# Attention projection moved from a closing stage into the opening of the experts, with expert rows added to the output by scatters

**Profile.** How to read it: one execution, slowest core, us unless ns; L and a number is a source line. 1 busy time by engine, 2 the same in 40 slices (tenths; PEclk the granted TensorE clock), 3 DMA queues, 4 the chain that set the end, 5 groups by cost and what they waited for, 6 DMA issues and landing times. The chain is left out here.

```text
span 4192.8 us, 85826 instructions
## 1 busy us (share of the span) xinstructions
PE 3806.2 (91%) x25410; PEld 2810.5 (67%) x25410; DVE 2746.8 (66%) x7247; ACT 2792.2 (67%) x6309; POOL 2094.7 (50%) x3037
## 2 busy tenths in 40 slices
PE   3479999999999999999999999649999999998977
PEld 3346777777777777777777777436776776776757
DVE  5646777777777777777777777546756756755521
ACT  2357777777777777777777777535665665666632
POOL 1106767767767767767767767523213213215220
PEclk8679999999999999999999999869999999999989
DMA  4371000000000000000000000056566566556546
GB/s 114 117 194 43 23 23 18 25 21 22 23 20 23 21 24 19 21 25 18 25 21 22 23 20 23 26 193 208 177 197 205 179 198 196 186 181 199 182 138 202
DMA packets 368348, 376.55 MB, mean 90 GB/s; under 512 B 37856, under 2 KB 326736, under 8 KB 368208
## 3 DMA queue, kind: packets, MB, share of 16 engines
q1 hardware_dynamic: 348352, 350.52, 27.4%
q0 software_dynamic: 10240, 22.04, 1.5%
q10 hardware_dynamic: 9616, 2.31, 0.3%
HBM read 286.37 MB, written 88.41 MB: 89 GB/s over the span
## 5 line engine op out<-in xcount | busy, mean ns | idle before, releaser
L1347 PE MATMUL psum<-at_qk 128*128 128x256 f32 (+1 forms) x2048 | 914.0, 528 | 6.8
L1085 DVE TENSOR_REDUCE at_nmax<-psum 128x2 f32<-128x256 f32 (+1 forms) x1024 | 562.0, 549 | 516.5 <-PE psum L1349 516.5
L1206 ACT ACTIVATE at_high<-psum 128x256 f16<-128x256 f32 (+1 forms) x1024 | 512.7, 501 | 370.6 <-PE psum L1364 370.6
L1197 ACT ACTIVATE at_prob<-psum,at_nmax 128x128 f32<-128x128 f32 (+1 forms) x2048 | 750.6, 426 | 2.9 <-DVE at_nmax L1085 2.8
L1093 DVE SCALAR_TENSOR_TENSOR at_low<-psum,at_high 128x256 f16<-128x256 f32 (+1 forms) x1024 | 566.7, 553 | 90.7 <-ACT at_high L1206 43.8
L1364 PEld LDWEIGHTS psum<-eye,at_prob 128*128 128x128 f32 x3072 | 367.6, 141 | 229.6 <-issue 126.9
L1364 PE MATMUL psum<-eye,at_prob 128*128 128x128 f32 x3072 | 502.8, 273 | 0.0
L1026 POOL TENSOR_TENSOR at_k_sin<-at_k_tok,sin 128x128 f32<-128x128 f32 x256 | 116.6, 456 | 759.9 <-ACT at_k_tok L1211 759.9
L1757 POOL DMA_INDIRECT d_rows<-stage,mo_idx x256 | 261.4, 1021 | 284.0 <-DVE mo_idx L2032 194.5
L1817 ACT ACTIVATE mo_yT<-psum,mo_wf 128x512 f32<-128x512 f32 x168 | 115.8, 689 | 398.4 <-PE psum L2187 398.4
L1380 PE MATMUL psum<-at_vals,at_high 128*128 128x99 bf16 x3072 | 370.5, 210 | 1.9 <-DVE at_low L1093 1.9
(11 more groups left out here) (288 smaller groups left out, 9675.7 us busy)
## 6 DMA issues: line engine op xcount, KB each, us to landing
mo_wr<-d_w SPq DMA_DIRECT2D x168, 768.0 KB, 4.2
mo_row<-d_rows SPq DMA_DIRECT2D x104, 272.0 KB, 4.4
mo_wf<-d_w SPq DMA_DIRECT2D x168, 132.0 KB, 4.3
stage<-d_rows SPq DMA_DIRECT2D x8, 2176.0 KB, 11.0
d_o<-at_o SPq DMA_DIRECT2D x128, 128.0 KB, 1.9
fi_o<-d_o SPq DMA_DIRECT2D x16, 1024.0 KB, 5.8
d_w<-mo_parts SPq DMA_DIRECT2D x16, 768.0 KB, 6.2
d_vs<-se_vals SPq DMA_DIRECT2D x8, 1056.0 KB, 6.5
```

The lines of the kernel that those rows point to most:

```text
L1085: nc.vector.tensor_reduce(nmax[:, u, :], S[u % 2][:, 0:2 * unit_keys(u)].rearrange("p (a k) -> p a k", a=2), AX.X, ALU.max, negate=True).t ...
L1197: last = nc.scalar.activation(prob[:, u % 2, k * n:(k + 1) * n], S[u % 2][:, k * n:(k + 1) * n], ACT.Exp, bias=nmax[:, u, k:k + 1])
L1206: nc.scalar.activation(high[:, u % 2, 0:n], PT[u % 2][:, 0:n], ACT.Copy, scale=WEIGHT_SCALE).then_inc(high_ready, 1)
L1347: nc.tensor.matmul(out, qk[:, h, t * P:(t + 1) * P], qk[:, base:base + h + 2:h + 1, 0:n], start=True, stop=False)
```

**Starting point.**

| what | before |
|---|---|
| time, median of 3 | 4197.65 us |
| the profiled execution's own time | 4194.82 us |
| its span | 4192.8 us |
| TensorE busy in the span | 3806.2 us (91%) |
| VectorE / ScalarE / GpSimd busy | 66% / 67% / 50% |
| mean granted TensorE clock | 0.958 |
| moved by DMA | 376.55 MB, mean 90 GB/s |

**Computes.**

```python
xn = _layernorm(x, axis=-1)
x = x + attention(xn) + experts(xn)

# the end of the attention: 16 heads of 32 values each, projected back
out = out.transpose(0, 2, 1, 3).reshape(B, T, N_HEAD * V_HEAD)
return out @ w_proj                      # [8192, 512] @ [512, 128]

# one layer of experts: the best 2 of 4 experts for each token
comb = jnp.einsum('bsk,bske->bse', vals, jax.nn.one_hot(idx, E, dtype=x.dtype))
return jnp.einsum('bse,ebsh->bsh', comb, expert_out)
```

**Patch.**

`finish` and `d_y` are dropped. The projection of the 16 chunks now runs at the start of `experts`, before the first slot; its result plus `x` is stored to the output, and the last two phases' scatters add the expert rows to the output in place (`compute_op=ALU.add`). The four weight preparations of the first layer stand between the chunks (`JOIN_PREPARE`), and the first expert chunk's normalisation and transpose at chunk 13 (`TURN_AT`). The small loads, the first expert weights, `w_proj` and the first four chunks of `d_o` are issued by the attention's queue program; their tiles live through both stages. In the routing of the first phase, shares and classes are computed ahead of the wait for GpSimd's power instead of behind it. A chunk's tokens are spread tile by tile over the partitions, so a transfer's pieces are 2 KB of `d_o` and 512 bytes of `x` and of the output.

```diff
+KT = HEADS * VD // P
+OB = 4
+JOIN_PREPARE = {0: (0, 1), 2: (2,), 4: (3,)}
+TURN_AT = 13
 # attention, queue program
+            sp.dma_start(st.table[:], a["c_table"]).then_inc(state_in, 16)
...
+            sp.dma_start(st.w_p[:], a["w_proj"].rearrange("(k p) c -> p k c", p=P)).then_inc(state_in, 16)
+            for w in range(2):
+                sp.dma_start(st.w1_raw[w][:], a["w1"][0, w]).then_inc(st.raw_in[w], 16)
...
             quads(sp, body)
             store(NQ - 1)
+            for k in range(OB):
+                sp.wait_ge(o_out, 16 * QUADS * (CHUNK // HALVES) * (k + 1))
+                sp.dma_start(st.o_tok[k][:], st.o_chunks[k]).then_inc(st.o_in[k], 16)
 # experts
+    x_chunks = a["x"].rearrange("b n c -> (b n) c").rearrange("(g t p) c -> g p t c", p=P, t=CHUNK)
+    out_chunks = out_rows.rearrange("(g t p) c -> g p t c", p=P, t=CHUNK)
 # GpSimd
-                        nc.gpsimd.indirect_dma_start(d_y.rearrange("t p c -> (t p) c"),
+                        nc.gpsimd.indirect_dma_start(out_rows,
                                                      bass.IndirectOffsetOnAxis(home[g][:, t:t + 1], 0),
-                                                     stage[g][:, t, 0:C], None).then_inc(y_out, 16)
+                                                     stage[g][:, t, 0:C], None, compute_op=ALU.add)\
+                            .then_inc(y_out, 16)
...
+            for k in range(2):
+                pool.wait_ge(join_out[k], 16 * (NCH // 2))
             for m in range(NPHASES - 2, NPHASES):
                 send_home(m)
 # ScalarE
+            def load_x(c):
+                wait(act, joined_ready, c - 2)
+                act.dma_start(x_tok[c % 3][:], x_chunks[c]).then_inc(x_in[c % 3], 16)
+            def turn_o(c):
+                for t in range(CHUNK):
+                    act.wait_ge(turned_ps, c * CHUNK + t + 1)
+                    nc.scalar.activation(oT[:, t % 2].rearrange("p k n -> p (k n)"), OT[t % 2],
+                                         ACT.Copy).then_inc(o_turned, 1)
+                if c + OB < NCH:
+                    act.dma_start(o_tok[c % OB][:], st.o_chunks[c + OB]).then_inc(st.o_in[c % OB], 16)
+                if c >= 1:
+                    store_joined(c - 1)
+                if c + 2 < NCH:
+                    load_x(c + 2)
+            def store_joined(c):
+                act.wait_ge(joined_ready, c + 1)
+                act.dma_start(out_chunks[c], joined[c % 2][:]).then_inc(join_out[c % 2], 16)
...
-            for w in range(EXPERTS):
-                prepare(w)
-            turned(0)
+            for c in range(NCH):
+                turn_o(c)
+                for w in JOIN_PREPARE.get(c, ()):
+                    prepare(w)
+                if c == TURN_AT:
+                    turned(0)
+            store_joined(NCH - 1)
 # VectorE
+            def join(c):
+                dve.wait_ge(joined_ps, 2 * (c + 1))
+                dve.wait_ge(x_in[c % 3], 16 * (c // 3 + 1))
+                wait(dve, join_out[c % 2], 16 * (c // 2))
+                nc.vector.tensor_tensor(joined[c % 2][:], JOIN[c % 2].rearrange("p (t c) -> p t c", c=C),
+                                        x_tok[c % 3][:], ALU.add).then_inc(joined_ready, 1)
...
+            route_shares(0)
+            route_classes(0)
             dve.wait_ge(rstd_ready, 1)
...
-            route_shares(0)
-            route_classes(0)
             route_places(0)
             route_needs(0)
             route_plan(0)
             dve.wait_ge(rows_turned, 2)
-            for w in range(EXPERTS):
-                prepare(w)
-            norm(0)
-            turned_low(0)
-            norm(1)
+            for c in range(NCH):
+                join(c)
+                for w in JOIN_PREPARE.get(c, ()):
+                    prepare(w)
+                if c + 1 == TURN_AT:
+                    norm(0)
+                if c == TURN_AT:
+                    turned_low(0)
+                    norm(1)
 # TensorE
+            def turn_tile(c, t):
+                for k in range(KT):
+                    last = nc.tensor.transpose(OT[t % 2][:, k * P:(k + 1) * P],
+                                               o_tok[c % OB][:, t, k * P:(k + 1) * P], st.eye[:])
+                last.then_inc(turned_ps, 1)
+            def project(c):
+                pe.wait_ge(st.o_in[c % OB], 16 * (c // OB + 1))
+                wait(pe, o_turned, c * CHUNK - 1)
+                turn_tile(c, 0)
+                for t in range(CHUNK):
+                    if t + 1 < CHUNK:
+                        wait(pe, o_turned, c * CHUNK + t)
+                        turn_tile(c, t + 1)
+                    pe.wait_ge(o_turned, c * CHUNK + t + 1)
+                    if t == 0:
+                        wait(pe, joined_ready, c - 1)
+                    for k in range(KT):
+                        last = nc.tensor.matmul(JOIN[c % 2][:, t * C:(t + 1) * C], oT[:, t % 2, k, :],
+                                                w_p[:, k, :], start=(k == 0), stop=(k == KT - 1))
+                    if t % 2 == 1:
+                        last.then_inc(joined_ps, 1)
...
-            count(0)
-            pe.wait_ge(rows_turned, 2)
-            for w in range(EXPERTS):
-                offsets(w)
-            turn(0)
+            for c in range(NCH):
+                project(c)
+                if c == 0:
+                    count(0)
+                    pe.wait_ge(rows_turned, 2)
+                for w in JOIN_PREPARE.get(c, ()):
+                    offsets(w)
+                if c == TURN_AT:
+                    turn(0)
+            pe.wait_ge(joined_ready, NCH)
...
-def finish(nc, a, st, out, ctx):
...
-        experts(nc, a, st, ctx)
-        finish(nc, a, st, out, ctx)
+        experts(nc, a, st, out, ctx)
```

More of the change, by code:

```diff
@@ L74 @@
 PREPARE = [9, 12, 16, 19]
+KT = HEADS * VD // P
+OB = 4
+NSMALL = 9
+JOIN_PREPARE = {0: (0, 1), 2: (2,), 4: (3,)}
+TURN_AT = 13
 WEIGHT_SCALE = 2.0 ** 14
@@ L1013, in _ @@
                     .then_inc(state_in, 16)
+            LE = LAYERS * EXPERTS
+            sp.dma_start(st.table[:], a["c_table"]).then_inc(state_in, 16)
+            sp.dma_start(st.prefix32[:], a["c_prefix"]).then_inc(state_in, 16)
+            sp.dma_start(st.b1_rows[:], a["b1"].rearrange("l e (f p) -> (l e f) p", p=P)).then_inc(state_in, 16)
+            for k, name in enumerate(("ln_g", "ln_b", "b2")):
+                sp.dma_start(st.gb_rows[k * LE:(k + 1) * LE, :],
+                             a[name].rearrange("l e c -> (l e) c")).then_inc(state_in, 16)
+            sp.dma_start(st.rw[:], a["router_w"].rearrange("l h e -> h l e")).then_inc(state_in, 16)
+            sp.dma_start(st.rb[:], a["router_b"].rearrange("(o l) e -> o (l e)", o=1).to_broadcast([P, LE]))\
+                .then_inc(state_in, 16)
+            sp.dma_start(st.w_p[:], a["w_proj"].rearrange("(k p) c -> p k c", p=P)).then_inc(state_in, 16)
+            for w in range(2):
+                sp.dma_start(st.w1_raw[w][:], a["w1"][0, w]).then_inc(st.raw_in[w], 16)
+                sp.dma_start(st.w2_raw[w][:], a["w2"][0, w].rearrange("(f p) c -> p f c", p=P))\
+                    .then_inc(st.raw_in[w], 16)
             quads(sp, body)
             store(NQ - 1)
+            for k in range(OB):
+                sp.wait_ge(o_out, 16 * QUADS * (CHUNK // HALVES) * (k + 1))
+                sp.dma_start(st.o_tok[k][:], st.o_chunks[k]).then_inc(st.o_in[k], 16)
             sp.wait_ge(o_out, 16 * NQ)
-            sp.wait_ge(state_in, 32)
+            sp.wait_ge(state_in, 32 + 16 * NSMALL)
         @block.gpsimd
@@ L1436, in attention, with experts @@
     tmp.close()
-def experts(nc, a, st, ctx):
+def experts(nc, a, st, out, ctx):
     def sem(name):
@@ L1451, in experts @@
     stage, logits, mv = st.stage, st.logits, st.mv
-    b1_rows = sb("mo_b1_rows", [LE * FT, P])
-    gb_rows = sb("mo_gb_rows", [3 * LE, C])
+    table, prefix32, b1_rows, gb_rows, rw, rb = st.table, st.prefix32, st.b1_rows, st.gb_rows, st.rw, st.rb
+    w1_raw, w2_raw = st.w1_raw, st.w2_raw
+    o_tok, w_p = st.o_tok, st.w_p
     b1T = sb("mo_b1T", [P, LE * FT])
     gbT = sb("mo_gbT", [P, 3 * LE])
[L1456 to L1459, removed]
     parts = [sb(f"mo_parts{k}", [P, WPART], F32R) for k in range(2)]
@@ L1493, in experts @@
     prefix = sb("mo_prefix", [P, P], BF16)
-    prefix32 = sb("mo_prefix32", [P, P])
     allone = sb("mo_allone", [P, P], BF16)
@@ L1503, in experts @@
     home = [sb(f"mo_home{g}", [P, GTILES], I32) for g in range(2)]
-    table = sb("mo_table", [P, NTABLE])
     bounds = sb("mo_bounds", [P, CLASSES + 1])
@@ L1520, in experts @@
     plan = [sb(f"mo_plan{g}", [P, NPLAN], I32) for g in range(2)]
+    oT = sb("mo_oT", [P, 2, KT, P])
+    x_tok = [sb(f"mo_x_tok{k}", [P, CHUNK, C]) for k in range(3)]
+    joined = [sb(f"mo_joined{k}", [P, CHUNK, C]) for k in range(2)]
     U = st.bank[0:4]
+    OT = st.bank[0:2]
+    JOIN = st.bank[4:6]
     YT = st.bank[4]
@@ L1529, in experts @@
```

(66 more changed lines are left out.)

**Predicted.** The closing stage vanishes and the projection chunks bound the opening, with TensorE (near 2813) and transfers (2811) almost equal limits. Sum: 4197.65 - 144.5 + 34 + 4 = 4091 us, range 4072 to 4116.

**Effect.** The edit saved 2.6% of the run time.

The changed kernel takes 4087.91 us (median of 4 runs, 4084.97 to 4088.94) against 4195.97 us for the kernel before, timed beside it (median of 4): a ratio of 0.9742, 95% interval 0.9725 to 0.9759. The profiled span falls from 4192.8 to 4086.9 us, by 105.9 us.

The account below looks back on a forecast made before the run.

Parts of the forecast that it names:

- The closing stage goes: End of the kernel, from 4048.28 to 4192.8: nothing else runs there, so all 144.5 us go.
- The opening grows by 34 us: Opening of the experts: the sixteen projection chunks end it, first expert matmul at 2822, 34 us later than 2788.36.
- 94 us for the chunks: Opening, TensorE: sixteen projection chunks at 5.89 us each when data are there, starting near 2706.
- 5 us for a stop until the routing is done: Opening, TensorE: a stop of some 5 us until VectorE has finished routing.
- 8 us for weight offsets: Opening, TensorE: 8 us for the weight offsets, part of the sum that ends near 2813.
- 9 us for two limits that don't pack perfectly: Opening: TensorE ends near 2813, transfers at 2811; limits so close don't pack perfectly, so 2822 was taken.
- the ceiling of 316 GB/s: Opening, transfers: at most 316 GB/s, so about 35 MB take 112 us from 2699, to 2811.
- This gains nothing: Opening: early loads and reordered routing bring the first scatter some 15 us forward, without gain, since chunks end the opening.
- 4 us for additions at the end: Tail of the kernel: 4 us added because the scatters' additions read before they write.
- The way to a slower kernel: Last scatters: some 5.5 us each against 3.2; 64 run some 145 us past the experts, about 4235 us; slower 0.04.

Follow-up runs that it names:

- a run with the same opening code: The changed kernel with plain scatters of the expert rows to the output in place of adding ones; 4085.23 us, ratio 0.9747.

**Why the prediction was right in its sum and where its terms were off.**

**The closing stage goes: right, and the main cause of the result.** The prediction let all 144.5 us of the closing stage go, since nothing else ran beside it. Measured, the stretch from the last addition of expert rows to the end fell from 160.1 to 15.8 us, by 144.3. That the rest of the change is not the cause is shown by two runs. The early loads and the new routing order alone, with the closing stage kept, took 4179.49 us, with 14.9 us gained in the opening. And without the projection, but with everything else of the change, the kernel took 4040.00 us: the projection costs 47.9 us of time where it now stands. With the loads of x and the stores that came along (5.7 us), work that took 144.3 us alone takes 54 us in the opening. There was room: with the early loads alone, TensorE was busy in the opening for 9.0 us from 2700 to 2760, at a mean DMA share (busy share of the 16 DMA engines) of 0.44.

**The opening grows by 34 us: the mechanism right, the size 5 us short.** It was said that the sixteen chunks would end the opening, the first expert matmul coming at 2822; they do, at 2827.3, and the opening grew by 38.9 us. The prediction added up 94 us for the chunks, 5 us for a stop until the routing is done, 8 us for weight offsets and 9 us for two limits that don't pack perfectly. These terms missed in both directions:

- The first chunk began at 2703.8, not 2706, as its load was already on its way. The weight offsets kept TensorE busy for 4.8 us, not 8.
- The stop for the routing was taken as 5 us and measured 8.4. It is not the routing alone: the second expert's offsets wait for the first preparation, which waits for the routing. With the second preparation put behind chunk 1 the stop shrank to 1.3 us and a wait of 8.2 us for the third expert's weights took its place, so that no time was gained (4088.57 us).
- A chunk was taken as 5.89 us throughout, read in the closing stage where the granted clock of TensorE was 1.00 (4063 to 4070). Chunks 0, 1 and 3 took 8.5, 8.4 and 9.3 us, together 8.5 us more than that: TensorE had stood still ahead of or within each, and their mean granted clock was 0.63, 0.64 and 0.82. The prediction left the clock out.
- The 5.89 us held at the end, but from 2753 to 2793 a chunk took 6.7 at a clock of 1.00. The cause is not the one that was argued, transfers at their limit: the ceiling of 316 GB/s, worked out from 234 GB/s at a share of 0.74, was passed by windows of 373. It is ScalarE, which issues the 512-byte transfers of x and of the output, up to 2.45 us each, and copies TensorE's transposed tiles behind them. With four tokens to a partition, the same bytes in pieces four times as long, most issues took about 0.45 us and chunks 5.89 us, and the kernel 4082.22 us. Its opening was 7.7 us shorter, of which 4.8 us lie in chunks 5 to 15; the rest lies where a run with the same opening code was shorter too. Whether fewer pieces quicken the issue itself or empty the queues sooner, no run shows.

**"This gains nothing", of the early loads and the routing order: wrong.** The argument was that chunks end the opening, so that an earlier routing is idle gain. But chunk 1 stands behind the routing on TensorE, so the routing's end is the start of fifteen of the sixteen chunks. With that part undone and the projection kept in the opening, the kernel took 4105.36 us, and the opening 18.2 us more. That is more than the same part brought alone (14.9); the small loads, queued behind the four chunk loads, landed 12.6 us after the stage began in that run, against 8.2 us in the kernel before. The step that failed is to call something off the critical path because it doesn't end the stretch, without asking what in the order of the engine that does end it waits for it.

**4 us for additions at the end: too much.** No row stood behind this term. Adding scatters take GpSimd 1.55 us to issue, plain ones 0.96, and still the stretch from the last addition of expert rows to the end is 15.8 us against 15.6 with plain scatters, a kernel that took 4085.23 us. The way to a slower kernel, scatters of 5.5 us against a pace of 3.2, did not come: within a block of four, issues follow each other by 1.86 us, inside that pace, and the experts' stretch is 1243.8 us either way.

The terms of the forecast add up to 106.5 us less, and the profiled span fell by 105.9. That they agree to 0.6 us is luck: the opening's 5 us too little and the end's 4 us too much nearly cancelled. The term that carried the forecast, the 144 us, was not luck. Of the 3 us between 4091 and 4087.91, 1.7 are the time before, 4197.65 us then and 4195.97 us beside the changed kernel.

**What to carry to other kernels.**

Work that runs alone at the end costs its whole latency chain; put into a stretch where the engines wait for something else, it costs only what sticks out of that stretch, here 54 us for 144. A time read where the granted clock was 1.00 was too low here for work that followed a wait (5.89 against 8.4 us). Before an earlier input is called worthless, walk the program order of the engine that ends the stretch: what one instruction in its middle waits for delays all that follows. And an engine that feeds another one with copies is a poor place to issue transfers of many small pieces: look at how long the issues last when the DMA engines are busy all the time, and make the pieces longer.

**What the runs showed of the hardware that was not expected.**

- Behind waits of TensorE of 2.7 and 8.4 us the granted clock was 0.50 for the first microseconds of work (2703.8 to 2709, 2724.6 to 2730), and eight transposes took 1.97 and 1.95 us; at 1.00 they took 1.04.
- The issue of one 256 KB load on ScalarE's queue lasted from 0.41 to 2.44 us with pieces of 512 bytes, the long ones (1.7 us and more) while the DMA share stood above 1.0; with pieces of 2 KB it lasted 0.36 to 1.09 us.
- Mixed loads and stores of one core moved 373 GB/s over 20 us with the change, 382 GB/s with the longer pieces. The Trainium skill, "DMA: Bandwidth & Descriptors", section "Specifications", gives about 358 GB/s as the memory's limit for one core, as half of a stack's 716 GB/s for two cores. This kernel runs on one core, and its windows lie above that half.
- Adding scatters made more packets of the same bytes: 17408 on the software queue for 22.04 MB, against 10240 with plain ones, at 2.2% and 1.5% of the engines' time. It did not show in the kernel's end.
